# Layer 0's token lists in DRAM: one 64-byte line per entry instead of 4 bytes, with the loads that this displaces

## The diff under test

An entry of layer 0's lists becomes a line of 16 equal int32 (64 bytes); layer 1's lists stay at one int32 for each entry. The fill of layer 0's lists is 2 MB instead of 128 KB, and comes after a large iota on GpSimd; two smaller iotas write the lines that the scatters send. The fetch brings 8 KB for each of 71 pieces instead of 512 bytes, into the place of the last two experts' down weights. So four of the down weights are loaded early as before, two when all scatters have landed, and two when VectorE has read the fetched lists. VectorE reads every 16th word.

```diff
+ENTRY = (16, 1)
+LATE_DOWN = 4
...
-    lists = [nc.dram_tensor(f"lists{l}", (E * NTOK, 1), I32, kind="Internal").ap() for l in range(2)]
+    lists = [nc.dram_tensor(f"lists{l}", (E * NTOK, ENTRY[l]), I32, kind="Internal").ap() for l in range(2)]
...
-        for l in range(2):
-            eng.dma_start(lists[l].rearrange("(p n) o -> p (n o)", p=P), itmp_rows).then_inc(s_zero, 16)
+        eng.dma_start(lists[1].rearrange("(p n) o -> p (n o)", p=P), itmp_rows).then_inc(s_zero, 16)
         load_x(5)
+        eng.wait_ge(s_lines, 2)
+        eng.dma_start(lists[0].rearrange("(p n) o -> p (n o)", p=P), line_rows).then_inc(s_zero, 16)
         for e in range(E):
             eng.dma_start(wgu0[:, e, :, :], ...).then_inc(s_wgu0, 16)
...
             if n == 1:
                 eng.wait_ge(s_zero, 32)
-                for e in range(E - 1):
+                for e in range(LATE_DOWN):
                     load_down(e)
-        N[0]["tr"].wait(eng, NSEQ - 1)
-        for v in (2, 3):
-            N[0]["stored"][v].wait(eng, NSEQ // len(XN0) - 1)
-        load_down(E - 1)
+        eng.wait_ge(s_scat[0], 16 * NT * TOPK)
+        for e in range(LATE_DOWN, E):
+            if e == E - 2:
+                eng.wait_ge(s_turned, 1)
+            load_down(e)
...
-                                       tok_i[:, k, t:t + 1], None).then_inc(s_scat[g], 16)
+                token = line_tok[:, k, t, :] if l == 0 else tok_i[:, k, t:t + 1]
+                eng.indirect_dma_start(lists[l], bass.IndirectOffsetOnAxis(slot_l[:, k, t:t + 1], 0), token, None).then_inc(s_scat[g], 16)
...
+        def list_lines():
+            eng.iota(line_rows.rearrange("p (n w) -> p n w", w=ENTRY[0]), [[1, E * NTOK // P], [0, ENTRY[0]]], base=TOPK * NTOK,
+                     channel_multiplier=E * NTOK // P).then_inc(s_lines, 1)
+            for k in range(TOPK):
+                ins = eng.iota(line_tok[:, k, :, :], [[P, NT], [0, ENTRY[0]]], base=k * NTOK, channel_multiplier=1)
+            ins.then_inc(s_lines, 1)
+            eng.wait_ge(s_lines, 2)
...
         for fronts, s, old in first_turns():
             for k in fronts:
                 front(k)
+                if k == 1:
+                    list_lines()
+        N[0]["tr"].wait(eng, NSEQ - 1)
+        for v in (2, 3):
+            N[0]["stored"][v].wait(eng, NSEQ // len(XN0) - 1)
         fetch_lists(0)
...
-            eng.tensor_copy(list_f[0:n, :], list_i[0:n, :]).then_inc(s_turned, 1)
+            got = line_list[0:n, :].rearrange("p (n w) -> p n w", w=ENTRY[0])[:, :, 0] if g == 0 else list_i[0:n, :]
+            eng.tensor_copy(list_f[0:n, :], got).then_inc(s_turned, 1)
```

More of the change, by code:

```diff
@@ L250, in program @@
     itmp_rows = ARENA[:, P:P + E * NTOK // P].bitcast(I32)
+    n_rows = E * NTOK // P * ENTRY[0]
+    line_rows = ARENA[:, 2 * P + E * NTOK // P:2 * P + E * NTOK // P + n_rows].bitcast(I32)
+    line_tok = ARENA[:, LATE_DOWN * I0 // P * D + 512:LATE_DOWN * I0 // P * D + 512 + TOPK * NT * ENTRY[0]].bitcast(I32).rearrange(
+        "p (k t w) -> p k t w", k=TOPK, w=ENTRY[0])
+    line_list = ARENA[:, (E - 2) * I0 // P * D:].bitcast(I32)
     w_in = sb("w_in", [P, KD, 2 * D + 2 * MS])
@@ L446, in program @@
     s_slots = sem("slots")
+    s_lines = sem("list_lines")
     s_zero, s_list, s_turned, s_lidx = (sem(n) for n in ("zero_lists", "list_rows", "list_turned", "list_index"))
@@ L722, in list_tokens @@
                 k, t = q // TB, m * TB + q % TB
-                eng.indirect_dma_start(lists[l], bass.IndirectOffsetOnAxis(slot_l[:, k, t:t + 1], 0),
-                                       tok_i[:, k, t:t + 1], None).then_inc(s_scat[g], 16)
+                token = line_tok[:, k, t, :] if l == 0 else tok_i[:, k, t:t + 1]
+                eng.indirect_dma_start(lists[l], bass.IndirectOffsetOnAxis(slot_l[:, k, t:t + 1], 0), token, None).then_inc(s_scat[g], 16)
         def fetch_lists(g):
@@ L729, in fetch_lists @@
             eng.wait_ge(s_lidx, g + 1)
-            eng.indirect_dma_start(list_i[0:n, :], None, lists[PARTS[g].l].rearrange("(b n) o -> b (n o)", n=P),
+            eng.indirect_dma_start(line_list[0:n, :] if g == 0 else list_i[0:n, :], None, lists[PARTS[g].l].rearrange("(b n) o -> b (n o)", n=P),
                                    bass.IndirectOffsetOnAxis(tx_i[0:n, :], 0)).then_inc(s_list, 16)
+        def list_lines():
[5 more added lines that the diff above has]
+            eng.wait_ge(s_lines, 2)
         def front(k):
```

## The program it belongs to

```python
xn = _layernorm(x, axis=-1)
x = x + mamba(xn, ...) + _L0_ffn_ref(xn, ...)       # layer 0
...
def _L0_ffn_ref(x, gate_w, w_gate_up, w_down, shared_gate_up, shared_down):
    shared_out = silu_and_mul(x @ shared_gate_up) @ shared_down
    probs = softmax(x @ gate_w)
    topk_w, topk_i = lax.top_k(probs, 2)            # 2 of 8 experts for each token
    topk_w = topk_w / sum(topk_w)
    # each expert e: combine[:, e] * (silu_and_mul(x @ w_gate_up[e]) @ w_down[e]), summed
    return moe_out + shared_out
```

## Where the time went without the edit

| | |
|---|---|
| time, median of 3 runs | 1443.59 us (1441.37 to 1444.46) |
| profiled execution, its own time | 1445.05 us |
| its span in the profile | 1443.0 us, mean granted clock 0.985 |
| TensorE matmul busy | 1351.4 us (94%) |
| VectorE busy | 867.0 us (60%) |
| GpSimd busy | 657.2 us (46%) |
| share of the chain that ended last: PE, DVE, POOL, DMA | 81%, 9%, 3%, 1% |
| all list scatters, both layers (L723) | 128, 977 ns each on GpSimd |

### Its profile

The page is one execution under the profiler, slowest core; times in us unless marked ns, Lnnn a source line. Parts: engine busy times, 40 slices in busy tenths (PEclk is TensorE's granted clock), DMA queues, the critical chain, the costliest instruction groups (busy, mean ns, idle before and its releaser), DMA issues.

```text
span 1443.0 us, 30013 instructions
## 1 busy us (share of the span) xinstructions
PE 1351.4 (94%) x10609; PEld 1110.7 (77%) x10625; DVE 867.0 (60%) x3075; ACT 514.6 (36%) x1102; POOL 657.2 (46%) x812
## 2 busy tenths in 40 slices
PE   7999999999999999899999889999998978999985
PEld 6888889999999999766666556666665646898874
DVE  4566434444444444399998788888888762333356
ACT  2222122222222222233333355555554534444431
POOL 2456423333333333355554144545444444777772
PEclk9999999999999999999999999999999979999998
DMA  9921111111111111500000111010100001333376
GB/s 344 196 54 31 15 53 52 45 52 45 52 46 51 49 49 45 173 15 0 0 0 0 56 35 45 24 46 24 46 29 26 10 1 38 97 102 102 114 237 234
DMA packets 69940, 94.90 MB, mean 66 GB/s; under 512 B 13401, under 2 KB 57433, under 8 KB 69808
## 3 DMA queue, kind: packets, MB, share of 16 engines
q1 hardware_dynamic: 51152, 53.92, 13.0%
q0 software_dynamic: 18656, 39.23, 8.7%
HBM read 60.66 MB, written 32.44 MB: 65 GB/s over the span
## 4 chain that ended last, share of the span: by engine, by line
PE 81%; DVE 9%; issue 3%; POOL 3%; DMA 1%; ACT 1%; SPq 0%; DVEq 0%; POOLq 0%
PE score L1711 47%; PE mixed L1711 18%; PE side L1711 11%; DVE score L1549 3%; PE side L1936 2%; DVE ARENA L1557 1%; POOL y_rows L788 1%; PE side L1721 1%; PE mixed L2108 1%; POOL ARENA L755 1%; DVE WGU L1549 1%; DMA sh_dn<-xn_rows,slot_tok 1%; DVE stats L1089 1%; DVE X L1668 1%; POOL XN L781 0%
## 5 line engine op out<-in xcount | busy, mean ns | idle before, releaser
L781 POOL DMA_INDIRECT XN<-xn_rows,slot_tok x111 | 108.3, 976 | 244.3 <-PE side L1936 208.0
L1711 PE MATMUL score<-xT,HT 128*128 128x128 f32 x1136 | 208.4, 276 | 0.0
L1549 DVE CUSTOM_DVE_ANT_0 score<-score,future_b 128x128 f32<-128x128 f32 (+1 forms) x512 | 167.8, 390 | 58.3 <-PE score L1711 57.9
L788 POOL DMA_INDIRECT y_rows<-sh_gu,slot_row x149 | 147.3, 989 | 90.2 <-ACT sh_gu L968 52.5
L816 POOL TENSOR_SCALAR_AFFINE_SELECT ARENA<-ARENA 128x256 f32<-128x256 f32 x256 | 103.8, 429 | 166.7 <-ACT ARENA L1000 166.0
L1711 PEld LDWEIGHTS score<-xT,HT 128*128 128x128 f32 x1136 | 166.9, 192 | 0.0
L1000 ACT ACTIVATE ARENA<-score 128x768 f32<-128x768 f32 x128 | 103.9, 811 | 147.1 <-PE score L1711 146.9
L1711 PE MATMUL score<-ARENA 32*128 32x256 f32 (+1 forms) x2048 | 128.4, 357 | 21.9 <-DVE WGU L1549 7.9
L1299 DVE COPY xT<-WGU 128x256 f32 x142 | 45.7, 363 | 169.6 <-PE score L1711 168.9
L723 POOL DMA_INDIRECT lists<-token_no,w_in x128 | 125.1, 977 | 35.1 <-issue 29.8
L968 ACT ACTIVATE sh_gu<-mixed 128x256 f32<-128x256 f32 x149 | 57.1, 383 | 219.9 <-PE mixed L1711 219.9
(11 more groups left out here) (251 smaller groups left out, 2697.3 us busy)
## 6 DMA issues: line engine op xcount, KB each, us to landing
WGU<-in_gu SPq DMA_DIRECT2D x8, 1024.0 KB, 14.6
WGU<-y_rows SPq DMA_DIRECT2D x32, 256.0 KB, 3.1
ARENA<-y_rows SPq DMA_DIRECT2D x32, 256.0 KB, 4.3
xn_rows<-XN SPq DMA_DIRECT2D x24, 256.0 KB
X<-in_u SPq DMA_DIRECT2D x16, 256.0 KB
ARENA<-in_dn SPq DMA_DIRECT2D x8, 512.0 KB, 8.7
out<-X SPq DMA_DIRECT2D x16, 256.0 KB, 4.0
y_rows<-sh_gu,slot_row POOLq DMA_INDIRECT x149, 2.4
```

The source lines that it names most:

```text
L781: x["got"][j % ring].mark(eng.indirect_dma_start(XG[j % ring], None, xn_rows[l], bass.IndirectOffsetOnAxis(slot_tok[:, j:j + 1], 0)))
L788: x["out"][j % YRING[l]].mark(eng.indirect_dma_start(y_rows[g], bass.IndirectOffsetOnAxis(slot_row[:, j:j + 1], 0), yo(l, j), None))
L1549: ins = eng.tensor_tensor_reduce(s, s, future, -1.0, BIG, ALU.add, ALU.min, NM[:, c, j, at:at + 1])
L1711: return eng.matmul(o, l, r, start=start, stop=stop)
```

## Expected

The prediction took TensorE as the bound of the first 204 us. Its sum was 1443.6 us minus a 1.5 us gain plus a 1.5 us cost, so 1443.6 us, range 1440.5 to 1448.

## Timing with the edit

Run time stayed within half a per cent, up by 0.36%.

| | before | after |
|---|---|---|
| time, median of 10 runs | 1442.79 us (1439.40 to 1444.55) | 1447.64 us (1446.07 to 1450.56) |
| ratio, with its 95% interval | | 1.0036 (1.0025 to 1.0047) |
| profiled execution, its time and span | 1445.05, 1443.0 us | 1447.5, 1445.3 us |
| mean granted clock | 0.985 | 0.982 |

The kernel is 4.85 us slower.

What follows compares the result with a forecast made beforehand.

Steps and rivals of the forecast that it cites:

- the strongest way to the slower side: Fill delays XN's first three stores, the first to 45 us; TensorE loses 5 us, regains nothing: 1448.5 us; slower by over 0.2%: 0.20.
- The bound: In the first 204 us TensorE is the bound; the chain of waits runs through its matmuls almost unbroken from 10 us.
- An earlier list moves nothing: Fetch's first reader on VectorE, at 190.42 us, comes by program order without idle time, so faster scatters gain zero.
- The late down weights have room: The two late pairs of down weights have room: 1 MB after 190.4 us, wanted at 203.5.
- The cost: 2 MB fill ahead of weights, X and XN stores delays them 5 us, later issue 1 or 2 more; counted 1.5 us.
- A store that lands at 42 costs TensorE 1 to 2 us: XN's fifth write, at 38.35 us, needs the first store landed; its TensorE transpose follows at 41.46; loss counted 1.5 us.
- The iotas: 4096 and twice 512 elements take 4 to 5 us, judged by the small iota (0.36 us for 256), off the path.
- Later stores have as many bytes ahead as before: Stores after the first have unchanged bytes ahead of them, since three down weights move away.
- Up to 2 us come back; I count 1.5: 64-byte lines clear DMA engines sooner at 54 to 70 us; TensorE's 32 matmuls just behind took 8.96 instead of 6.91 us.

Runs made afterwards that it cites:

- the later issue alone: Kernel before plus the change's three iotas on GpSimd, SyncE waiting for them before the gate/up weights, fills still 128 KB: 1443.99 us, ratio 1.0005.

## Looking back

### Why the prediction was right in its range and wrong in its likeliest case

The kernel took 1447.64 us, inside the range of 1440.5 to 1448, but the forecast was no change (1443.6). It lies 0.36 us inside the upper end. What came is nearly the case that it named as the strongest way to the slower side (first store near 45 us, 1448.5 us). The main cause of the slowdown is the list fill, grown from 128 KB to 2 MB and queued ahead of the weights and of the first store of XN. With that fill alone added to the kernel before, the time was 1448.72 us against 1443.09 (ratio 1.0047, 1.0027 to 1.0066); with the whole change kept and only the first stores moved ahead of 3 MB of weights, it was 1440.34 us (ratio to before 0.9975, 0.9959 to 0.9991). The traces have the link between the two: the store's last completion moved from 37.82 to 43.94 us, and VectorE's write into its buffer began 0.09 us behind it.

- **The bound, right.** TensorE is the bound of this stage, and what delays it is lost. TensorE was 5.06 us behind at 51.9 us, and the medians are 4.85 us apart.
- **An earlier list moves nothing, right, for a weaker reason than it seemed.** The prediction took the fetch's first reader on VectorE to come by program order, with no wait. GpSimd's wait for the scatters fell from 13.11 to 2.22 us and TensorE gained nothing from it. But the prediction did not price the fetch of 8 KB pieces. It was issued at 172.25 us and landed about 198, so the list was read later than before (198.27 us instead of 190.42), and VectorE waited 4.85 us for it. That this stayed off TensorE's path is shown by the changed kernel with its first stores moved ahead, which keeps the slow fetch and ran at 1440.34 us.
- **The late down weights have room, right.** TensorE shows no wait for them up to the end of the stage, though the last pair was issued only after 198.27 us and not after 190.4; the same kernel shows it in the time.
- **The cost, right in mechanism, mis-sized.** "A store that lands at 42 costs TensorE 1 to 2 us": the write that needs this store started at 44.03 us, and the cost was 5.06. Two things were wrong in the term. The first store before was put at 36 us by counting bytes at 400 GB/s, and landed at 37.82, with almost no slack before the write at 38.35. The 6 us added for the change were right: it landed at 43.94, 6.12 us later. The fill alone gives 43.49, the later issue alone 39.24. And the price of a stall was taken as its length. TensorE waited 3.12 us, and then the granted clock fell to half, 1.2 GHz, from before 47 to after 49 us, so that 24 matmuls took 5.94 instead of 4.25 us: 1.7 us more. The rest of the 5.06 is 0.17 us in the transposes and a start about 0.1 us later. With the fill halved, the wait was 0.46 us, the matmuls took 4.25 us, and the time was back at that of before (ratio 1.0001).
- **The iotas: off the path, as predicted, and somewhat longer** (5.62 us measured; 4 to 5 were counted, and the one row named, taken in proportion, would give 7.2). **"Later stores have as many bytes ahead as before" is not exact:** 2 MB of fill came and 1.5 MB of down weights went. No later write of XN held TensorE, so it cost nothing.
- **"Up to 2 us come back; I count 1.5": in the pair of traces yes, in the medians not shown.** The prediction took a gap of about 2 us in TensorE's work near 71 us for a loss by the 4-byte scatters. The change's trace has no such gap: TensorE, 5.06 us behind at 51.9 us, is 3.0 us behind at 83.5, which is most of why the two spans differ by 2.3 us and not by 4.85. But one trace was read as if it were every execution. Of three further kernels with 4-byte scatters and seven early down weights, one had such a gap; over 52 to 75 us the three lost 1.54, 0.49 and 0 us, while before lost 1.16 and no kernel with wider entries lost anything. That narrow scatters slow the other transfers is shown by comparison: SyncE's packets took 0.13 to 0.22 us each on the mean in the five kernels with 4-byte entries, one of them with the down weights moved away, and 0.046 to 0.050 in the three with 32 or 64 bytes. One way from there to TensorE is shown too: the third store of XN was completed at 57.86 us in the kernel before with early stores, against 52.60 in the change, and TensorE waited 1.27 us for the write behind it. That the scatters also caused the gap near 71 us is not shown.
- **What stays open.** The change with its first two stores moved ahead was 0.25% faster than before. Moving only the stores in the kernel before gave 1.0010 (0.9991 to 1.0030); moving the stores and the down weights, on another chip, gave 1.0000 (0.9990 to 1.0009). So the wider entries are left as a candidate, but the clock of the later stages plays in: mean granted clocks of 0.987 or more stand in 8 of its 12 executions and in 6 of 35 of before, and these took 1438.52 to 1441.71 and 1439.71 to 1441.57 us. No run shows why it is granted more often.

The Trainium skill, page "DMA: Bandwidth & Descriptors", section "Issuing engines are not separate DMA queues", says that DMAs issued by different engines share the same 16 DMA engines and interleave there. The traces agree as far as they go: both queues' packets are counted on the same 16 engines, and SyncE's took 0.206 us each beside scatters of 4 bytes and 0.047 beside scatters of 64. How the one slows the other, no run shows. For the clock, the Trainium skill's page "TensorE: Matmul & The Clock Gate", section "Part 1: The HAM clock gate", knows the two levels of 1.2 and 2.4 GHz by how busy TensorE has been. The trace agrees, with 0.50 granted after the stall of 3.12 us and 1.00 with a wait of 0.46 us.

### What to carry to other kernels

What is widened for the sake of one transfer has to be initialised too, and that fill is a transfer of its own: look for what stands behind it in the same queue, and put small stores that free a buffer ahead of large loads that are wanted much later. Price a stall of a saturated TensorE, if it is as long as the 3 us here, as its wait plus the matmuls that follow at half clock. And before a gap in one trace is counted as a gain, see whether that execution's time is above the kernel's median, for then the gap may be part of the excess, and look for it in a second trace. And when the DMA engines look full, see whose packets fill them: the small transfers may cost others more time than they take themselves.

### What the runs showed of the hardware that was not expected

- A stall of 3.12 us is followed by about 3 us at a granted clock of 0.50, which begins only 1 to 2 us after the matmuls are back (1.00 from 44.8 to 46 us). The kernel with the added fill shows the same, 2.9 us of wait and 24 matmuls in 5.94 us; a wait of 0.46 us, and one of 1.27 us at 57.5 us in the kernel before with early stores, left it at 1.00.
- The indirect fetch of 71 pieces of 8 KB (582 KB) moves at 23 to 30 GB/s and takes about 24 us, while ordinary loads reach 400 GB/s. The trace's packet records have its 71 packets one behind the other, 0.31 us each, over 21.8 us. Here is the DMA view of after, 172 to 215 us in 40 slices of 1.1 us; behind the first four slices, which hold two down weights, the fetch runs alone up to 198 us:

```profile
DMA  5999100000000000100000000459952440347972
GB/s 83 327 383 202 23 30 30 23 23 30 23 30 23 30 23 30 38 30 23 30 23 30 23 23 0 50 167 388 358 184 80 122 122 0 122 102 205 408 260 61
```

- Scatters of 4 bytes take little time of the DMA engines themselves (2.8% over 52 to 75 us) and yet the 1 KB packets of SyncE's queue beside them take 0.206 us on the mean, against 0.047 us beside scatters of 64 bytes and 0.050 beside scatters of 32.
- An iota of 128 x 4096 int32 took 4.38 us on GpSimd, and two of 128 x 512 together 1.24.
